# Grouping the transposes and the context products of an attention kernel two key blocks at a time

**Profile.** One profiled execution on the slowest core, in us unless ns is written; L12 is line 12 of the kernel. 1 busy time (PEld: TensorE's weight loads), 2 busy tenths in 40 slices (PEclk: granted clock), 3 DMA queues, 4 the chain that ended last, 5 costly groups with the idle time before them and its releaser, 6 DMA issues.

```text
span 1105.8 us, 16928 instructions
## 1 busy us (share of the span) xinstructions
PE 1043.2 (94%) x5272; PEld 836.7 (76%) x5272; DVE 834.2 (75%) x1640; ACT 626.4 (57%) x1175; POOL 562.9 (51%) x440
## 2 busy tenths in 40 slices
PE   6899999999989999999999999999999999999887
PEld 5667887878868787878877788787887878787675
DVE  6988768787767877787776876778777887768765
ACT  3444666556645566456654566555665556655554
POOL 2856644485354754467354664448535574446100
PEclk9999999999999999999999999999999999999999
DMA  6010100011000110001100011000110010000000
GB/s 201 29 29 20 49 29 1 1 30 39 29 3 1 58 36 4 2 20 39 39 1 3 20 49 29 1 1 27 42 29 1 1 58 20 1 11 20 9 21 19
DMA packets 33679, 28.22 MB, mean 26 GB/s; under 512 B 1840, under 2 KB 26928, under 8 KB 33584
## 3 DMA queue, kind: packets, MB, share of 16 engines
q1 hardware_dynamic: 32336, 25.43, 7.4%
q10 hardware_dynamic: 1248, 1.62, 0.4%
HBM read 24.95 MB, written 2.10 MB: 24 GB/s over the span
## 4 chain that ended last, share of the span: by engine, by line
PE 74%; DVE 15%; issue 6%; ACT 3%; DMA 0%; DVEq 0%; ACTq 0%
PE turn L1149 11%; PE ctx L1178 6%; PE proj L1009 6%; PE proj L1011 6%; PE proj L1010 6%; PE ctx L1182 6%; PE ctx L1180 6%; PE score L1037 5%; PE score L1039 5%; PE score L1038 5%; DVE probs L718 4%; PE ctx L981 4%; PE ctx L982 4%; PE ctx L983 4%; DVE neg_max L703 2%
## 5 line engine op out<-in xcount | busy, mean ns | idle before, releaser
L681 DVE TENSOR_TENSOR pT_lo<-turn,pT_hi 128x512 fp32r<-128x512 f32 x288 | 195.7, 689 | 119.8 <-ACT pT_hi L633 116.7
L551 ACT ACTIVATE probs<-score,neg_max 128x128 f32<-128x128 f32 (+7 forms) x256 | 189.6, 741 | 142.6 <-DVE neg_max L703 137.6
L633 ACT ACTIVATE pT_hi<-turn 128x512 fp32r<-128x512 f32 x288 | 168.0, 596 | 146.9 <-PE turn L1149 144.8
L1149 PE MATMUL turn<-ident,probs 128*128 128x128 f32 x1152 | 173.2, 278 | 30.3 <-DVE probs L718 16.4
L703 DVE TENSOR_REDUCE neg_max<-score 128x1 f32<-128x128 f32 (+7 forms) x256 | 194.0, 758 | 8.8
L440 POOL TENSOR_TENSOR rot<-rot,sin_sb 128x512 f32<-128x512 f32 x75 | 103.0, 1373 | 191.6 <-ACT rot L535 191.6
L1149 PEld LDWEIGHTS turn<-ident,probs 128*128 128x128 f32 x1152 | 130.7, 140 | 90.9 <-DVE pT_lo L681 34.5
L1009 PE MATMUL proj<-xT_hi,w_hi 128*128 128x512 f32 x372 | 153.6, 413 | 8.0 <-DVE straight L691 5.7
L437 POOL TENSOR_TENSOR straight<-straight,cos_sb 128x512 f32<-128x512 f32 x30 | 41.6, 1388 | 213.0 <-ACT rot L544 213.0
L1011 PE MATMUL proj<-xT_hi,w_lo 128*128 128x512 f32 x372 | 146.3, 393 | 0.0
L1010 PE MATMUL proj<-xT_lo,w_hi 128*128 128x512 f32 x372 | 146.2, 393 | 0.0
(11 more groups left out here) (96 smaller groups left out, 1900.7 us busy)
## 6 DMA issues: line engine op xcount, KB each, us to landing
wo_stage<-wo SPq DMA_DIRECT2D x32, 256.0 KB, 3.2
w_stage<-wq SPq DMA_DIRECT2D x32, 256.0 KB, 2.8
acc<-x SPq DMA_DIRECT2D x4, 512.0 KB, 6.2
w_stage<-wk SPq DMA_DIRECT2D x8, 256.0 KB, 3.0
w_stage<-wv SPq DMA_DIRECT2D x8, 256.0 KB, 3.4
out<-acc SPq DMA_DIRECT2D x8, 256.0 KB, 2.0
cos_sb<-cos_t ACTq DMA_DIRECT2D x1, 512.0 KB, 6.7
sin_sb<-sin_t ACTq DMA_DIRECT2D x1, 512.0 KB, 7.6
```

The costliest lines, as they stand in the source:

```text
L551: act.activation(probs[:, h, 0:w], score_ps[h % 2][:, b:b + w], ACT.Exp, bias=neg_max[:, h:h + 1], accum_out=row_sum[:, h:h + 1]).then_inc ...
L681: return dve.tensor_tensor(out_lo, src_ps, hi.bitcast(F32), ALU.subtract)
L1149: last = pe.transpose(turn_ps[(PRE_TURNS + u) % 2][:, h * P:(h + 1) * P], probs[:, h, t * P:(t + 1) * P], ident[:])
```

**Old kernel.**

| what | value |
|---|---|
| time, median of 3 runs | 1106.37 us (1106.25 to 1111.36) |
| span of the profiled execution | 1105.8 us |
| PE busy | 1043.2 us (94%) |
| VectorE (DVE) busy | 834.2 us (75%) |
| ScalarE (ACT) busy | 626.4 us (57%) |
| GpSimd (POOL) busy | 562.9 us (51%) |
| turns of the probabilities, L1149 | x1152, 173.2 us busy, 30.3 us idle before them |
| context products, L1178, L1180, L1182 | x288 each, 129.6, 112.8 and 113.7 us busy |
| pT_hi (ACT) and pT_lo (DVE) | x288 each, 168.0 and 195.7 us busy |
| granted TensorE clock | 9 tenths or more in all 40 slices |

**Computes.**

```python
x = hidden_states                      # (1, 1024, 512) f32
xn = layernorm(x)
q, k, v = xn@Wq + bq, xn@Wk + bk, xn@Wv + bv    # 32 query heads, 8 key/value heads, D = 128
q, k = rope(q), rope(k)
scores = einsum('bgrsd,bgtd->bgrst', q, k) / sqrt(128)   # 4 query heads share one key head
probs = softmax(where(causal, scores, min))
ctx = einsum('bgrst,bgtd->bgrsd', probs, v)
out = x + ctx @ Wo + bo + ffn(xn)
```

**Change tried.** The loop over the key blocks of a step goes by pairs: first both turns ahead (of blocks t+2 and t+3), then the six context products of blocks t and t+1. The turn of V and the next step's first score stand ahead of the last pair (which is a single block where i is even). No instruction is added or dropped, and the other engines' programs stay as they are.

```diff
-                    for t in range(i + 1):
-                        if t == i and v:
+                    for first in range(0, i + 1, 2):
+                        pair = range(first, min(first + 2, i + 1))
+                        if pair[-1] == i and v:
                             pe.wait_ge(v_taken, v_index(it, *v[2]) + 1)
                             pe.wait_ge(turn_lo, turns + v[0] - 1)
                             turn_v(PRE_TURNS + v[0])
-                        if t == i and not last_step:
+                        if pair[-1] == i and not last_step:
                             score(it, ls + 1, 0)
-                        if t + 2 <= i:
-                            turn(t + 2)
-                        u, p = turn_local(ls, t, final), block_local(ls, t)
-                        if t == 0:
-                            pe.wait_ge(acc_added, it * STEPS + NT + ls)
-                        pe.wait_ge(turn_lo, turns + u + 1)
-                        slot, b = half_slot(gl, t // (NT // 2)), t % (NT // 2)
-                        pe.matmul(ctx_ps[:, :], v_hi[:, slot, b, :], pT_hi[:, p % PT_SLOTS, :],
-                                  start=(t == 0), stop=False)
...
-                        last.then_inc(block_summed, 1)
+                        for t in pair:
+                            if t + 2 <= i:
+                                turn(t + 2)
+                        for t in pair:
+                            u, p = turn_local(ls, t, final), block_local(ls, t)
+                            if t == 0:
+                                pe.wait_ge(acc_added, it * STEPS + NT + ls)
+                            pe.wait_ge(turn_lo, turns + u + 1)
+                            slot, b = half_slot(gl, t // (NT // 2)), t % (NT // 2)
+                            pe.matmul(ctx_ps[:, :], v_hi[:, slot, b, :], pT_hi[:, p % PT_SLOTS, :],
+                                      start=(t == 0), stop=False)
...
+                            last.then_inc(block_summed, 1)
```

More of the change, by code:

```diff
@@ L1168, in one_pass @@
                             turn_v(PRE_TURNS + v[0])
-                        if t == i and not last_step:
+                        if pair[-1] == i and not last_step:
                             score(it, ls + 1, 0)
-                        if t + 2 <= i:
-                            turn(t + 2)
-                        u, p = turn_local(ls, t, final), block_local(ls, t)
-                        if t == 0:
-                            pe.wait_ge(acc_added, it * STEPS + NT + ls)
-                        pe.wait_ge(turn_lo, turns + u + 1)
-                        slot, b = half_slot(gl, t // (NT // 2)), t % (NT // 2)
-                        pe.matmul(ctx_ps[:, :], v_hi[:, slot, b, :], pT_hi[:, p % PT_SLOTS, :],
-                                  start=(t == 0), stop=False)
[L1180 to L1183, removed]
-                        last.then_inc(block_summed, 1)
+                        for t in pair:
[9 more added lines that the diff above has]
+                                      start=(t == 0), stop=False)
+                            pe.matmul(ctx_ps[:, :], v_lo[:, slot, b, :], pT_hi[:, p % PT_SLOTS, :],
+                                      start=False, stop=False)
+                            last = pe.matmul(ctx_ps[:, :], v_hi[:, slot, b, :], pT_lo[:, p % PT_SLOTS, :],
+                                             start=False, stop=(t == i))
+                            last.then_inc(block_summed, 1)
                     if not last_step:
```

**Effect.** The edit cost 2.4% of the run time.

| | before | after |
|---|---|---|
| time, median | 1108.83 us (1106.25 to 1111.36, 4 runs) | 1134.86 us (1133.57 to 1136.83, 4 runs) |
| ratio | | 1.0237, 95% interval 1.0213 to 1.0262 |
| span of the profiled execution | 1105.8 us | 1135.0 us |

The account below looks back on a forecast made before the run. TensorE was taken to set the pace, 1.13 us per block. Loop stalls and step heads, 3.0 us per key head, less 0.9 us give 2.1 us; times 8 is 17 us, 1106 + 17 = 1123 us, range 1110 to 1135.

Parts of the forecast that it names:

- fewer switches between turns and products: In TensorE's loop: switches are halved but cost nothing that can be saved; eight turns take 0.79 us, four 0.36 us.
- the step heads: At the start of i = 3 to 7, the second turn waits for pT_lo of block 1, 0.2 us each.
- four stalls of 0.5 us inside the loop: Pairs followed by another pair of turns wait for block t's slot: once in i = 5, once in 6, twice in 7.
- the credit of 0.9 us per key head: Taken off 3.0 us for the old order's small waits and the next score coming 0.77 us sooner in odd steps.
- The rival to the other side: Earlier score starts softmax sooner in odd steps, loop stalls fall into existing waits: about 1100 us; chance of faster 0.06.

**Why the prediction was wrong.**

**The cause of the loss.** The change made the kernel 26.0 us slower (1108.83 to 1134.86 us) because it puts the turn (transpose) of block t+3, with its wait for pT_lo of block t+1 (the low part of the turned block, which VectorE makes from ScalarE's pT_hi), ahead of block t's three products, which TensorE, working in order, then cannot use to cover that wait. TensorE waited for pT_lo at a turn 55 times instead of 11. Query block i = 3, with four key blocks, grew by 0.16 us, and those with five to eight key blocks by 0.5 to 1.1 us each. With a fourth slot (buffer) for pT_hi in both orders, so that no pT_hi waits for a product, the pairs still cost 18.6 us (1117.76 to 1136.32 us): some two thirds are the order alone. The rest goes with the slot that block t's later products free late: 3.28 us per key head with three slots, 2.25 us with four. How much of the seven-block step's part is the slot is less sure, since with four slots another delay, of a VectorE cast, stands in that step in both orders.

**The direction and the ground of it held.** The forecast was slower, with no saving from fewer switches between turns and products. Eight turns take 0.79 us where four take 0.36 us, and the six products behind them 1.47 us where two groups of three take 1.54 us, so what the fewer switches give in the products is gone in the turns. The two-block step, in which the change moves nothing but the score and a turn of V, kept its length within 0.02 us.

**The stalls were sized well in sum.** Forecast were 1.0 us per key head for the step heads (the second turn of the first pair waits) and 2.0 us for four stalls of 0.5 us inside the loop; the first loop stall of an eight-block step, read in the trace after, costs 0.56 us. With only blocks 0 and 1 of each step handled as a pair, and the old order behind them, the kernel took 1117.40 us against 1108.47 us and the steps grew by 1.20 us per key head, against 3.28 us with all pairs, so 2.08 us are the loop's. Where they lie was partly wrong: the head was taken as 0.2 us in each of five steps, but it was 0.53 and 0.55 us in the steps of five and seven key blocks and nearly nothing in those of six and eight. In the former ScalarE makes a half copy of another job between pT_hi of blocks 0 and 1. Moving that copy one block later, in both orders, took the loss of the five-block step from 0.54 to 0.11 us. That the heads' sum came out near 1.0 us, with other sizes than forecast in each step, is in part luck.

**The step that failed: the credit of 0.9 us per key head.** The forecast took it off "for the small waits that the single order already had and for the next score, which comes 0.77 us sooner in odd steps". The early score alone gave nothing: with only it and the turn of V moved, the kernel took 1108.44 us against 1108.47 us. The waits of the old order left nothing to take off either. Its one regular wait for pT_lo at a turn, 0.78 us in the eight-block step, stands in the changed kernel as 0.77 us. Its smaller ones did take in the head's stall of the six- and eight-block steps, 0.1 to 0.2 us each, but the growth of the steps, which is measured net of them, is 3.28 us, more than the 3.0 us forecast before any credit. Without the credit the sum is 3.0 x 8 = 24 us, close to the 26.0 us measured; with it, it was 17 us, and the time came out at the range's upper edge: 1134.86 us against 1135 us, and 1135.1 us by the ratio of the two sets of runs (1108.83 x 1.0237).

**One mechanism was given too much.** All four loop stalls were put down to the slot. In the six-block step it has no part: the turn of block 5 starts 7.53 us into the step in both orders, because a half copy (rot) of ScalarE's makes pT_hi of block 3 late. The trace after, with that copy, pT_hi of block 3 and the turn of block 5:

```profile
544.54 0.68 ACT L535 ACTIVATE rot<-proj,bias_now 64x512 f32<-64x512 f32 x1
545.25 0.60 ACT L633 ACTIVATE pT_hi<-turn 128x512 fp32r<-128x512 f32 x1
...
546.63 0.66 PE L1149 MATMUL turn<-ident,probs 128*128 128x128 f32 x4 [0.55 <-DVE pT_lo L681]
```

And in the trace before:

```profile
532.81 0.68 ACT L535 ACTIVATE rot<-proj,bias_now 64x512 f32<-64x512 f32 x1
533.52 0.60 ACT L633 ACTIVATE pT_hi<-turn 128x512 fp32r<-128x512 f32 x1
```

The old order has block 2's products done by the time of that turn, the pairs do not, and with the fourth slot the step still lost 0.52 us. Only in the seven- and eight-block steps and in the last key head did the slot show.

**The rival to the other side** (the earlier score starts the softmax sooner and the stalls fall into waits that were there, 1100 us) has no support: with the score alone moved nothing was gained, and TensorE's idle time at the turns for the probabilities is 16.4 us in 32 waits in both traces.

**A remainder that is not shown.** In the last key head of the changed kernel's trace the granted clock of TensorE was mostly at its lower level, 1.2 GHz, in two stretches of 4 us (0.59 and 0.60); the run with only the score and the turn of V moved had one such drop, and its last key head was 1.65 us longer, so two drops are about 3 us (an estimate) of the 29.2 us between the two profiled spans, and of the 5.4 us by which the last key head grew. What brings them was not isolated.

**What to carry to other kernels.**

On an engine that works in order, grouping instructions of a kind saves only what a switch costs; measure that first: here eight turns in a row took 0.79 us and four took 0.36 us, and the products gained no more than the turns lost, so there was nothing to save. What grouping moves is the place of every wait: ask of each wait that comes forward what ready work now stands behind it, and of each release that goes back which buffer depth (here three slots) was just enough. And take no credit for an earlier start before the engine that would use it is seen to wait for it.

**What the runs showed of the hardware.**

**VectorE and GpSimd hold each other up, and less than 0.1 us decides which of them pays.** The old order with a fourth slot for pT_hi took 1117.76 us against the 1108.47 us of the kernel before, 9.3 us more. The first pT_lo of a step starts about 0.1 us later in most steps, and the steps other than i = 6 grew by 0.2 us at most; 1.05 us came in step i = 6 (seven key blocks) of six key heads by one cast (6.3 us in all). Its row and GpSimd's beside it:

```profile
692.42 1.54 DVE L762 CAST wo_hi<-wo_stage 128x512 fp32r<-128x512 f32 x1
```

```profile
691.15 1.29 POOL L439 TENSOR_TENSOR straight<-straight,cos_sb 128x512 f32<-128x512 f32 x1 [11.09 <-ACT rot L546]
692.40 1.29 POOL L442 TENSOR_TENSOR rot<-rot,sin_sb 128x512 f32<-128x512 f32 x1
```

The same two in the kernel before:

```profile
685.70 0.42 DVE L759 CAST wo_hi<-wo_stage 128x512 fp32r<-128x512 f32 x1
```

```profile
685.76 1.50 POOL L440 TENSOR_TENSOR rot<-rot,sin_sb 128x512 f32<-128x512 f32 x1
```

When GpSimd's operation started 0.02 us ahead of the cast, the cast took 1.54 us and ended at 693.96, just behind GpSimd's 693.69; when the cast was 0.06 us ahead, it took 0.42 us and GpSimd's operation was the longer one. The Trainium skill, page "GPSIMD Engine Reference", section "Specifications", says that GpSimd's SBUF interfaces are shared with VectorE and that it contends with VectorE instructions in a two-port mode or with two SBUF inputs; these rows agree that the two engines block each other; in which mode the cast ran they do not show. The old order with ScalarE's half copies one block later took 1103.19 us against 1107.88 us, and gained 0.55 us in step i = 3 (four key blocks) in the same coin. One normalisation of the probabilities took 0.53 us there; it began near the end of one GpSimd operation and was through 0.21 us after the next one began:

```profile
619.35 0.53 DVE L718 TENSOR_SCALAR probs<-probs,row_inv 128x512 f32<-128x512 f32 x1
```

```profile
618.30 1.29 POOL L444 TENSOR_TENSOR qT_hi<-straight,rot 128x512 fp32r<-128x512 f32 x1
619.67 1.36 POOL L446 TENSOR_TENSOR straight<-straight,rot 128x512 f32<-128x512 f32 x1
```

It had taken 1.08 us in the kernel before, where it began inside a GpSimd operation that ran on to 622.75 (621.46 + 1.29):

```profile
621.95 1.08 DVE L718 TENSOR_SCALAR probs<-probs,row_inv 128x512 f32<-128x512 f32 x1
```

```profile
621.46 1.29 POOL L446 TENSOR_TENSOR straight<-straight,rot 128x512 f32<-128x512 f32 x1
```

That GpSimd is the reason there too is read from these times; no run took GpSimd's work away.

**The granted clock can drop in the thin last key head.** Stretches of the changed kernel's trace (busy us by engine, then the granted clock, DMA share, GB/s):

```profile
1072.00:1076.00 4.00, 2.29 (x13) 1.36 (x13) 3.20 (x8) 2.87 (x5) 0.00 (x0) 0.98 0.15 58
1076.00:1080.00 4.00, 4.00 (x18) 3.47 (x16) 1.37 (x3) 1.19 (x2) 0.00 (x0) 0.59 0.05 14
...
1116.00:1120.00 4.00, 3.65 (x14) 2.99 (x15) 1.58 (x3) 1.21 (x3) 0.00 (x0) 0.60 0.17 63
```

Granted 0.59 and 0.60 is mostly the lower level, 1.2 GHz. Ahead of the first of these stretches TensorE had waited 1.20 us for pT_lo, up to the turn at 1075.69. The kernel before had the same wait of 1.20 us, up to its turn at 1051.58, and kept 1.00 behind it:

```profile
1052.00:1056.00 4.00, 4.00 (x27) 3.40 (x25) 2.20 (x4) 2.14 (x4) 0.00 (x0) 1.00 0.03 7
```

The run with only the score and the turn of V moved, whose other steps did not change, had one such drop there too (a granted clock of 0.93 over 1050 to 1070 us), and its last key head was 1.65 us longer. The old order with the half copies later had one as well:

```profile
1047.00:1051.00 4.00, 4.00 (x16) 3.21 (x17) 1.76 (x3) 1.19 (x2) 0.00 (x0) 0.57 0.13 43
```

So a drop costs about 1.6 us (an estimate from the first of these runs), and it does not need the pairs. The two kernels with four slots, by pairs and in the old order, had none in the last key head; with the half copies later the pairs had two, and the run that pairs only blocks 0 and 1 had one (0.57 to 0.58 over 4 us each). Whether the pairs make a drop likelier is open.
